# A penalty matmul with 8 rows is given 128 rows, the added ones zero

**Trace summary.** How to read it: one execution, slowest core, us unless ns; L and a number is a source line. 1 busy time by engine, 2 the same in 40 slices (tenths; PEclk the granted TensorE clock), 3 DMA queues, 4 the chain that set the end, 5 groups by cost and what they waited for, 6 DMA issues and landing times.

```text
span 106.7 us, 2133 instructions
## 1 busy us (share of the span) xinstructions
PE 96.4 (90%) x658; PEld 82.3 (77%) x658; DVE 72.0 (67%) x294; ACT 53.2 (50%) x159; POOL 31.3 (29%) x58
## 2 busy tenths in 40 slices
PE   4978975599979999999999999999998998998990
PEld 4966845487858799879987998799877986987890
DVE  2087989936965875587558755875577858639651
ACT  0417482427765676457546754675354345253210
POOL 2076399470257200810081008100700600000000
PEclk9999999759999999999999999999999999999999
DMA  3994000000000000100010001000100001010003
GB/s 48 293 337 110 0 0 3 0 6 0 0 0 0 3 0 6 47 2 0 3 49 1 0 0 49 0 0 0 49 6 0 0 3 49 0 49 6 0 0 98
DMA packets 5226, 3.25 MB, mean 30 GB/s; under 512 B 353, under 2 KB 4962, under 8 KB 5218
## 3 DMA queue, kind: packets, MB, share of 16 engines
q1 hardware_dynamic: 4784, 2.36, 7.9%
q10 hardware_dynamic: 434, 0.79, 2.8%
HBM read 2.10 MB, written 1.05 MB: 30 GB/s over the span
## 4 chain that ended last, share of the span: by engine, by line
PE 71%; DVE 6%; ACT 3%; issue 1%
PE down_bank L856 11%; PE gate_up_even L847 5%; PE attn_bank L807 3%; PE gate_up_odd L847 3%; PE score_bank L790 3%; PE turn_bank L768 3%; PE gate_up_even L848 3%; PE gate_up_even L849 3%; PE gate_up_even L845 3%; PE score_bank L807 2%; PE probs_bank L783 2%; PE gate_up_odd L848 2%; PE gate_up_odd L849 2%; PE probs_bank L799 2%; PE score_bank L847 2%; PE query_bank L777 2%
## 5 line engine op out<-in xcount | busy, mean ns | idle before, releaser
L856 PE MATMUL down_bank<-down_w,hid_t 128*128 128x128 f32 x112 | 16.9, 276 | 0.0
L231 POOL TENSOR_TENSOR var<-mv,eps 128x2 f32<-128x2 f32 x8 | 1.6, 195 | 45.0 <-DVE mv L550 45.0
L856 PEld LDWEIGHTS down_bank<-down_w,hid_t 128*128 128x128 f32 x112 | 14.6, 191 | 0.2
L593 DVE TENSOR_TENSOR xs_lo<-turn_bank,xs_hi 128x256 fp32r<-128x256 f32 x8 | 3.4, 425 | 9.3 <-ACT xs_hi L383 9.3
L389 ACT ACTIVATE tanh_g<-gate_up_even 128x256 f32<-128x256 f32 x12 | 4.6, 384 | 8.4 <-PE gate_up_even L849 8.4
L600 DVE SCALAR_TENSOR_TENSOR silu<-tanh_g,gate_up_even 128x256 f32<-128x256 f32 x12 | 5.0, 416 | 5.2 <-ACT tanh_g L389 5.0
L847 PE MATMUL gate_up_even<-xs_hi,gate_up_lo 128*128 128x256 f32 x24 | 8.0, 333 | 0.0
L372 ACT ACTIVATE xs<-xm,route_w 128x128 f32<-128x128 f32 x16 | 5.5, 393 | 3.0 <-DVE route_w L589 3.0
L848 PE MATMUL gate_up_even<-xs_lo,gate_up_hi 128*128 128x256 f32 x24 | 6.7, 281 | 0.0
L849 PE MATMUL gate_up_even<-xs_hi,gate_up_hi 128*128 128x256 f32 x24 | 6.7, 280 | 0.0
L486 DVE BATCH_NORM_STATS2 stats<-x_all 128x6 f32<-128x128 f32 x16 | 3.4, 276 | 4.4 <-DMA x_all<-in_x 4.4
(11 more groups left out here) (208 smaller groups left out, 288.4 us busy)
## 6 DMA issues: line engine op xcount, KB each, us to landing
out_x<-y_all SPq DMA_DIRECT2D x8, 128.0 KB, 1.8
x_all<-in_x SPq DMA_DIRECT2D x1, 768.0 KB, 7.9
gate_up<-in_gate_up_t ACTq DMA_DIRECT2D x1, 512.0 KB, 6.7
attn_sb<-in_attn_w ACTq DMA_DIRECT2D x1, 257.5 KB, 3.5
x_all<-in_x SPq DMA_DIRECT2D x1, 256.0 KB, 4.3
down_w<-in_down_t SPq DMA_DIRECT2D x1, 256.0 KB, 8.1
bo_row<-in_bo ACTq DMA_DIRECT2D x1, 0.5 KB
router_w<-in_router_t ACTq DMA_DIRECT2D x1, 4.0 KB, 6.6
```

Source lines behind the costliest of these rows:

```text
L856: last = nc.tensor.matmul(target[:, cols(t)], hid_t[:, p, c, cols(t)], down_w[:, c, :], start=(c == 0), stop=(c == CHUNKS - 1))
```

**Timings so far.**

- time, median of 3 runs: 108.0 us (106.73 to 108.49)
- the profiled execution's own time: 108.5 us
- its span, first to last instruction: 106.7 us
- TensorE matmul busy: 96.4 us, 90%
- TensorE weight load busy (overlaps): 82.3 us, 77%
- VectorE busy: 72.0 us, 67%
- ScalarE busy: 53.2 us, 50%
- GpSimd busy: 31.3 us, 29%
- TensorE's granted clock, mean: 0.984

**Task.**

```python
logits = x @ gate_w.T
sel = jnp.argmax(logits, axis=-1)
rw = jax.nn.sigmoid(jnp.max(logits, axis=-1))
for e in range(n_exp):
    mask = (sel == e).astype(x.dtype)
    xs = x * (rw * mask)[:, None]
    g = xs @ w_gate[e].T
    u = xs @ w_up[e].T
    out = out + u * jax.nn.silu(g) @ w_down[e].T
```

**Modification.** Both operands of the penalty matmul get 128 partitions. `penalty` is filled over all of them by the same two GpSimd instructions, whose pattern sets only the rows 0 to 7. `unrouted_t` is cleared once at the start by VectorE; ScalarE still writes rows 0 to 7 of it, and waits for the clearing before the first write.

```diff
-        penalty = sb("penalty", [EXPERTS, CHUNKS, PER_CHUNK, HIDDEN], BF16)
+        penalty = sb("penalty", [P, CHUNKS, PER_CHUNK, HIDDEN], BF16)
...
-        unrouted_t = sb("unrouted_t", [EXPERTS, 2, SEQ], BF16)
+        unrouted_t = sb("unrouted_t", [P, 2, SEQ], BF16)
...
+        unrouted_cleared = sem("unrouted_cleared")
...
             def keep_unrouted(j, p):
                 act.wait_ge(unrouted_turned, j + 1)
-                nc.scalar.activation(unrouted_t[:, p, :], query_bank[0:EXPERTS, 0:SEQ], ACT.Copy
+                nc.scalar.activation(unrouted_t[0:EXPERTS, p, :], query_bank[0:EXPERTS, 0:SEQ], ACT.Copy
                                      ).then_inc(unrouted_t_ready, 1)
...
             round_xs(0, 0)
+            act.wait_ge(unrouted_cleared, 1)
             keep_unrouted(0, 0)
...
             nc.vector.memset(ones[:, :], 1.0).then_inc(filled, 1)
 
+            nc.vector.memset(unrouted_t[:, :, :], 0.0).then_inc(unrouted_cleared, 1)
             nc.vector.memset(x_all[:, TILES:TILES + BT, :], 0.0)
```

**Outcome.** The kernel now needs 8.0% less time.

| | before | after |
|---|---|---|
| median of 10 runs each | 107.98 us (106.73 to 108.6) | 98.7 us (98.5 to 100.08) |
| ratio, 95% interval | | 0.9196 (0.914 to 0.9252) |
| the profiled execution's own time | 108.5 us | 100.0 us |
| its span | 106.7 us | 98.2 us |
| TensorE matmul busy | 96.4 us, 90% | 87.7 us, 89% |

The kernel became 8% faster. Single executions of either kernel lie in two groups some 1.3 us apart, which the medians (107.98 - 98.7 = 9.3 us) and the ratio (8.7 us) mix, while the means of the two upper groups (108.3 and 99.9 us) and of the two lower ones (106.9 and 98.6 us) are 8.4 and 8.3 us apart. The spans of the two profiled executions are 106.7 - 98.2 = 8.5 us apart, and the gain is read as about 8.5 us, as the spans can be cut into stretches.

What follows compares the result with a forecast made beforehand. The prediction took TensorE, busy for 90% of the span, to bound the kernel where the change acts. Its terms, 9.6 - 0.3 - 1.3 = 8.0 us, led from 108.0 to 100.0 us, range 97.9 to 102.8 us.

Steps and rivals of the forecast that it cites:

- The cause: Around each penalty matmul, 8 rows between 128-row products leave weight loads unhidden; full height saves 0.30 us per chunk, 9.6 us.
- bf16: At the penalty matmul, the operand type as the reason for the gaps; the prediction called height likelier.
- The number of rows: At the penalty matmul, weight loads are not hidden when rows change from 128 to 8 and back; 128 rows close the gaps.
- What is added: VectorE clearing in idle time before the input lands and wider, not longer GpSimd fills; neither on the path.
- The prediction's way to a slower end: At the penalty, bf16/f32r switching keeps the gaps and loads add 3.2 us: 111.2 us; slower by over 2%: 0.03.
- The discount: Taken off the 9.6 us: 0.3 us for waiting first chunks, 1.3 us for meeting ScalarE and VectorE sooner.
- The term for the first chunks: Three first chunks already wait for xs_lo, so only the gap behind the penalty goes there; 0.3 us off.
- the idea that a faster TensorE meets VectorE: In the loop and last batches, TensorE meets ScalarE and VectorE sooner; 1.3 us off, an estimate.

**Why the prediction was right in direction and place, and where it was off.**

**The cause.** The prediction said that the penalty matmul of 8 rows between products of 128 rows breaks the overlap of weight loads and matmuls, at 0.30 us per chunk, and that full height would close the gap. Measured: three steps around the penalty fell from 0.65 to 0.36 us, 0.29 us in each of 32 chunks, 9.3 us in all. That this is the main cause is shown from four sides. With the wide tiles kept and the matmul alone put back to 8 rows, the kernel took 107.55 us, 0.9997 of before. With 64 rows it took 107.12 us and with 72 rows 98.59 us. With 8 rows in the type of the neighbouring products the three steps took 0.74 us, so bf16 is not the reason. And with the short matmul issued twice in a row, the step between the two was 0.11 us, as between full ones: what costs is the change of height, once in and once out. The weight loads show what is paid: before, the penalty's load and the next one ran in the open, 0.09 + 0.19 = 0.28 us for a loss of 0.29, and with the f32r penalty 0.18 + 0.19 = 0.37 us for a loss of 0.38; in the kernel after, the second load starts 0.01 us behind the first, where it was 0.21 us.

The Trainium skill's page "TensorEngine Tiling (Array Packing)", section "Tiling Modes", lists modes of 128, 64 and 32 rows and says that changing the mode "drains the TensorE". The jump between 64 and 72 rows (0.64 to 0.36 us) agrees with it, if the mode follows from the operand's height; no run here changed the mode in any other way.

**The number of rows.** The prediction took the number of rows itself as the reason. It is coarser than that: 72 rows do as well as 128 (98.59 and 98.7 us), while 64 do no better than 8. The forecast did not suffer, since the change went all the way.

**What is added.** The clearing and the fills were put at nothing, and the stretch up to the loop is indeed 32.2 us in both kernels. The prediction's way to a slower end had the gaps stay and the wider penalty weights load 0.10 us longer in the open; that 0.10 us is shown by no run, as the penalty's load takes 0.096 us with 128 rows against 0.090 with 8. The Trainium skill's page "TensorE: Matmul & The Clock Gate", section "LDWEIGHTS (loading the stationary operand)", has the load's time go with the columns and not with the rows, and these two loads agree.

**The discount.** This is the step that was mis-sized. From 9.6 us the prediction took 0.3 us for first chunks that start after a wait, and an estimate of 1.3 us for ScalarE and VectorE in the loop and behind it: 1.6 us. Lost were 9.3 - 8.5 = 0.8 us, half of that. In the loop nothing was lost: its 16 chunks gave 4.6 us, the full 16 x 0.29, and TensorE stayed busy through all 38.1 us of it. Behind the loop 0.7 us were lost. The term for the first chunks was right in kind: two of the three still waited and gained 0.10 us less each, 0.2 us, while the third wait went. For the rest, the chain runs along VectorE for 5.7 us there: a new wait for hidden values cost 0.50 us, of which the wait that went gave 0.34 back, and the late transposes of weighted tokens cost 0.31. So the idea that a faster TensorE meets VectorE was right in the last batches and wrong for the loop. By the spans the gain was 8.5 us where 8.0 were forecast: 0.8 us more from the discount, 0.3 us less from 0.29 instead of 0.30 us per chunk. The median, 98.7 us where 100.0 were forecast and inside the range of 97.9 to 102.8, lies another 0.8 us lower, as the two medians are 9.3 us apart and the two spans 8.5; that part is chance. And 8.5 lies as near to 8.0 as it does because the two misses partly cancel, which is luck.

**What to carry to other kernels.**

In a stream of matmuls, compare the starts of a matmul with few rows and of its neighbours, not its own duration: the 8-row penalty showed 0.28 us like a full product, while the steps around it held 0.29 us of weight loads that nothing covered. Where few rows stand between full ones, try zero rows: lifted from 8 rows to 72, the operand cost no more time in the stream than a full one (98.59 us), and 64 rows were not enough (107.12 us). Where that cannot be done, put the short ones side by side: the second of two cost 0.11 us, and the change was paid once for both. And look at what comes next: after the gain the last batches hung on VectorE.

**What the runs showed of the hardware that was not expected.**

TensorE's granted clock was at half, 1.2 of 2.4 GHz, for a short stretch in several of the executions, and where the stretch fell moved the span. The busy time and the granted clock (the column behind POOL) in windows of 2 us, first of the kernel before, then of the kernel with 72 rows:

```profile
9.00:11.00 2.00, 1.88 (x12) 1.53 (x11) 1.82 (x11) 1.89 (x4) 1.16 (x4) 1.00 0.05 12
...
17.00:19.00 2.00, 0.56 (x6) 0.37 (x4) 1.93 (x5) 0.47 (x3) 2.00 (x4) 1.00 0.00 0
...
21.00:23.00 2.00, 2.00 (x6) 1.45 (x6) 1.22 (x7) 0.00 (x0) 1.32 (x3) 0.50 0.03 8
```

```profile
7.00:9.00 2.00, 1.03 (x7) 0.88 (x8) 1.47 (x6) 0.45 (x2) 1.77 (x4) 1.00 1.06 283
9.00:11.00 2.00, 2.00 (x9) 1.79 (x8) 1.82 (x11) 1.26 (x4) 1.22 (x4) 0.54 0.03 7
...
21.00:23.00 2.00, 1.76 (x13) 1.44 (x12) 1.11 (x7) 1.25 (x3) 1.32 (x3) 1.00 0.04 8
```

Between 21 and 23 us the kernel before issued 6 matmuls at half clock, with TensorE never idle, and the kernel with 72 rows 13 at full clock. Ahead of the fall, from 17 to 19 us, TensorE had been busy for 0.56 us of 2; but the kernel with 64 rows was as idle there (0.41 us) and kept the full clock. In the kernel with 72 rows the clock was low at 9 to 11 us instead, after two microseconds with 1.03 us of work. The two kernels with the early fall have spans of 105.1 us (64 rows) and 96.8 us (72 rows), 8.3 us apart; the two with the late fall 106.7 us (before) and 98.2 us (after), 8.5 us apart. The late fall comes with 1.4 to 1.6 us more in either pair, so only profiles with the fall in the same place are fit to be compared by their spans. Why it falls early in one execution and late in another was not tried. The column can also miss a fall: with 8 rows in f32r it reads 1.00 throughout, yet the four matmuls into score_bank near 10 us took 1.99 us there, as in the kernel with 72 rows (1.98 us), where they fall into the low stretch, and 1.13 us in the kernel before, at full clock.
